# A recommender's product network: fp32 tables for the looked-up columns of tiles 0 and 1, and the last tile's sums rotated on TensorE

### Which function is being tuned?

```python
emb = tables[jnp.arange(F)[None, :], sparse]              # B x 32 x 64
Lz = jnp.einsum('bfe,dfe->bd', emb, Wz) + bz
inner = jnp.einsum('bie,bje->bij', emb, emb)              # 32 x 32
Lp_inner = jnp.einsum('bij,dij->bd', inner, Wpi) + bpi
s = emb.sum(axis=1)
outer = s[:, :, None] * s[:, None, :]                     # 64 x 64
Lp_outer = jnp.einsum('bij,dij->bd', outer, Wpo) + bpo
L1 = Lz + Lp_inner + Lp_outer + B1                        # 256 wide
h = jnp.tanh(jnp.concatenate([L1, dense], axis=1) @ W1 + b1)
h = jnp.tanh(h @ W2 + b2)
out = (h @ W3 + b3)[:, 0]
```

### What was edited?

Tiles 0 and 1 take their two table columns from the fp32 tables as they were loaded, by `fetch_exact`, with fp32 one-hot marks, and GpSimd gathers 30 columns for tile 0 too. The split into bf16 parts stays, with its pieces interleaved between the two engines and placed among the work on tile 0; the first step waits for it. The mirrored half of the outer weights is loaded within the first step, into the buffer of the fp32 tables, and added there; the second step waits for it. In the last tile TensorE rotates the sums by products with shifted unit matrices, in five rounds, instead of the way over DRAM; VectorE multiplies each round from PSUM, and the outer products stand before the inner ones.

```diff
...
-wpo_mirror = rot_pairs[:].rearrange("p a c n -> p (a c n)").rearrange("p (c n) -> p c n", n=D1)
+wpo_mirror = hot_raw[:].rearrange("p n a c -> p (n a c)")[:, 0:NR * D1].rearrange("p (c n) -> p c n", n=D1)
+turns_sb = hot_raw[0:E].rearrange("p n a c -> p (n a c)")[:, 0:NR * P].rearrange("p (c n) -> p c n", n=P)
+exact_one_hot = xg[:, 1].rearrange("p b f -> p (b f)")[:, 0:NH * C1 * TB].rearrange(
+    "p (n a b) -> p n a b", n=NH, a=C1)
...
+ROUNDS = [(c, min(c + 4, NR)) for c in range(0, NR, 4)]
+ps_rot = [ps_t, s_bank]
+HOT_TMP = [bank[:].rearrange("p c n -> p (c n)")[:, 0:HC] for bank in (ps_l1, ps_mlp, s_bank)]
+HOT_TMP.append(ps_hot[:, 3 * 512:3 * 512 + HC])
+PIECES = NH * C1
...
-    with sp.Fori(0, NT) as t:
...
+    rotate_sums(0)
+    sp.wait_ge(wpo_summed, SUM_STEPS)
+    sp.dma_start(turns_sb, turns).then_inc(turns_loaded, DMA_INC)
+    with sp.Fori(1, NT - 1) as t:
+        rotate_sums(t)
...
-            for c in (COLD[j] if t > 0 else range(j * CQ, (j + 1) * CQ)):
+            for c in COLD[j]:
...
-    def contract_inner(t):
+    def contract_inner(t, ends=False):
         for j in range(JW):
-            mm = nc.tensor.matmul(l1_out, gram[:, j, :], wpi_sb[:, j, :], start=False, stop=False)
+            mm = nc.tensor.matmul(l1_out, gram[:, j, :], wpi_sb[:, j, :], start=False,
+                                  stop=(ends and j == JW - 1))
...
+    def turn_sums(r):
+        pe.wait_ge(s_ready, NT)
+        if r >= 2:
+            pe.wait_ge(round_paired, r - 1)
+        lo, hi = ROUNDS[r]
+        for c in range(lo, hi):
+            k = P if c < NR - 1 else E
+            mm = nc.tensor.matmul(ps_rot[r % 2][0:k, c - lo, :], turns_sb[:, c, 0:k], s_twice[0:E, :],
+                                  start=True, stop=True)
+        mm.then_inc(s_turned, 1)
+    def contract_rounds(lo, hi):
+        for r in range(lo, hi):
+            pe.wait_ge(round_paired, r + 1)
+            for c in range(*ROUNDS[r]):
+                k = P if c < NR - 1 else E
+                nc.tensor.matmul(l1_out, pairs[0:k, c, :], wpo_sb[0:k, c, :], start=False, stop=False)
...
+    def fetch_exact(t, n):
+        pe.wait_ge(one_hot_ready, t * NH + n + 1)
+        for a in range(C1):
+            mm = nc.tensor.matmul(HOT_PS[n], exact_one_hot[:, n, a, :], hot_raw[:, n, a, :],
+                                  start=(a == 0), stop=(a == C1 - 1))
+        mm.then_inc(hot_fetched, 1)
...
     pe.wait_ge(id_loaded, 2 * DMA_INC)
-    for j in range(NQ):
-        transposes(0, 0, 1, j)
-    pe.wait_ge(hot_split, NH * C1)
+    spread_quotients(0)
+    pe.wait_ge(hot_loaded, NH * DMA_INC)
+    fetch_exact(0, 0)
+    transposes(0, 0, 1, 0)
+    fetch_exact(0, 1)
+    transposes(0, 0, 1, 1)
     spread_quotients(1)
-    for n in range(NH):
-        fetch_hot(1, n)
+    fetch_exact(1, 0)
+    transposes(0, 0, 1, 2)
+    fetch_exact(1, 1)
+    transposes(0, 0, 1, 3)
     pe.wait_ge(wz_loaded, DMA_INC)
     pe.wait_ge(wpi_loaded, DMA_INC)
+    pe.wait_ge(mlp_loaded, 6 * DMA_INC)
+    pe.wait_ge(hot_split, PIECES)
+    step(1, 1, 1, first=True)
     pe.wait_ge(wpo_summed, SUM_STEPS)
-    pe.wait_ge(mlp_loaded, 6 * DMA_INC)
-    step(1, 1, 1, first=True)
...
     layer1(t - 1)
-    contract_linear(t, parity, KQ, 2 * KQ)
+    contract_linear(t, parity, KQ, 3 * KQ)
+    layer2(t - 1)
     grams(t, parity, 0)
+    sum_halves(t)
+    layer3(t - 1)
     grams(t, parity, 1)
-    sum_halves(t)
-    layer2(t - 1)
-    contract_linear(t, parity, 2 * KQ, 3 * KQ)
-    layer3(t - 1)
+    pe.wait_ge(turns_loaded, DMA_INC)
+    turn_sums(0)
+    turn_sums(1)
+    contract_linear(t, parity, 3 * KQ, FH)
     grams(t, parity, 2)
-    contract_linear(t, parity, 3 * KQ, FH)
+    turn_sums(2)
+    turn_sums(3)
+    contract_rounds(0, 2)
+    turn_sums(4)
     grams(t, parity, 3)
+    contract_rounds(2, 5)
     grams_moved(t)
-    contract_inner(t)
-    contract_outer(t)
+    contract_inner(t, ends=True)
...
+    def take_high(i):
+        n, a = divmod(i, C1)
+        piece = HOT_TMP[i % 4]
+        dve.wait_ge(hot_high, n + 1)
+        dve.wait_ge(hot_in_psum, i + 1)
+        nc.vector.tensor_tensor(piece, piece, hot_tab[:, n, 0, a, :], ALU.subtract).then_inc(hot_left, 1)
+    def take_mid(i):
+        n, a = divmod(i, C1)
+        dve.wait_ge(hot_mid, i + 1)
+        dve.wait_ge(hot_left, i + 1)
+        nc.vector.tensor_tensor(hot_tab[:, n, 2, a, :], HOT_TMP[i % 4], hot_tab[:, n, 1, a, :],
+                                ALU.subtract).then_inc(hot_split, 1)
+    def split_pieces(lo, hi):
+        for i in range(lo, hi):
+            take_high(i)
+            take_mid(i - 2)
+    def add_mirror(lo, hi):
+        for i in range(lo, hi):
+            dve.wait_ge(wpo_loaded, DMA_INC)
+            dve.wait_ge(mirror_in_psum, i + 1)
+            both = wpo_sb[:, 2 * i:2 * i + 2, :].rearrange("p c n -> p (c n)")
+            nc.vector.tensor_tensor(both, both, ps_sum[i % 2][:].rearrange("p c n -> p (c n)"),
+                                    ALU.add).then_inc(wpo_summed, 1)
...
-            nc.vector.tensor_tensor(one_hot[:, n], ps_g[:, 0, n, :].unsqueeze(1).to_broadcast([P, C1, TB]),
+            marks = exact_one_hot if isinstance(t, int) and t < 2 else one_hot
+            nc.vector.tensor_tensor(marks[:, n], ps_g[:, 0, n, :].unsqueeze(1).to_broadcast([P, C1, TB]),
...
+    def pair_round(r):
+        lo, hi = ROUNDS[r]
+        k = P if hi < NR else E
+        dve.wait_ge(s_turned, r + 1)
+        nc.vector.tensor_tensor(pairs[0:k, lo:hi, :], ps_rot[r % 2][0:k, 0:hi - lo, :],
+                                s_twice[0:k].unsqueeze(1).to_broadcast([k, hi - lo, TB]),
+                                ALU.mult).then_inc(round_paired, 1)
...
         quarter_in(t, parity, 0)
         form_pairs(b)
+        if first:
+            add_mirror(0, 2)
         quarter_in(t, parity, 1)
         if not last:
...
         quarter_sum(t, parity, 1)
+        if first:
+            add_mirror(2, 6)
...
             pick_hot(t + 1, 1 - parity, 1)
+            if first:
+                add_mirror(6, SUM_STEPS)
...
     divide_hot()
+    next_quotients(0)
+    mark_hot(0)
+    take_high(0)
+    take_high(1)
+    split_pieces(2, 4)
     next_quotients(1)
     quarter_in(0, 0, 0)
+    pick_hot(0, 0, 0)
+    split_pieces(4, C1)
     quarter_sum(0, 0, 0)
-    split_hot(0)
     quarter_in(0, 0, 1)
+    pick_hot(0, 0, 1)
+    mark_hot(1)
+    split_pieces(C1, 10)
     quarter_sum(0, 0, 1)
-    split_hot(1)
-    for j in range(2, NQ):
-        quarter_in(0, 0, j)
-        quarter_sum(0, 0, j)
-    mark_hot(1)
-    for n in range(NH):
-        pick_hot(1, 1, n)
-    dve.wait_ge(wpo_loaded, 2 * DMA_INC)
-    for i in range(SUM_STEPS):
-        dve.wait_ge(mirror_in_psum, i + 1)
-        both = wpo_sb[:, 2 * i:2 * i + 2, :].rearrange("p c n -> p (c n)")
-        nc.vector.tensor_tensor(both, both, ps_sum[i % 2][:].rearrange("p c n -> p (c n)"),
-                                ALU.add).then_inc(wpo_summed, 1)
+    quarter_in(0, 0, 2)
+    pick_hot(1, 1, 0)
+    split_pieces(10, 13)
+    quarter_in(0, 0, 3)
+    pick_hot(1, 1, 1)
+    quarter_sum(0, 0, 2)
+    quarter_sum(0, 0, 3)
+    split_pieces(13, PIECES)
+    take_mid(PIECES - 2)
+    take_mid(PIECES - 1)
     dve.wait_ge(bias_step, 3)
...
     sum_quarters(NT - 1)
-    for g in range(NQ):
-        gram_lo(NT - 1, g)
-    form_pairs(NT - 1)
+    gram_lo(NT - 1, 0)
+    pair_round(0)
+    pair_round(1)
+    gram_lo(NT - 1, 1)
+    pair_round(2)
+    pair_round(3)
+    pair_round(4)
+    gram_lo(NT - 1, 2)
+    gram_lo(NT - 1, 3)
...
-    def halve_hot(n):
+    def high_parts(n):
         act.wait_ge(hot_loaded, NH * DMA_INC)
-        for a in range(C1):
-            i = n * C1 + a
-            if i >= 4:
-                act.wait_ge(hot_split, i - 3)
-            nc.scalar.copy(hot_tab[:, n, 0, a, :], hot_raw[:, n, a, :])
-            nc.scalar.copy(HOT_TMP[i % 4], hot_raw[:, n, a, :]).then_inc(hot_high, 1)
-            act.wait_ge(hot_left, i + 1)
-            nc.scalar.copy(hot_tab[:, n, 1, a, :], HOT_TMP[i % 4]).then_inc(hot_mid, 1)
+        nc.scalar.copy(hot_tab[:, n, 0], hot_raw[:, n]).then_inc(hot_high, 1)
+    def piece_to_psum(i):
+        n, a = divmod(i, C1)
+        if i >= 4:
+            act.wait_ge(hot_split, i - 3)
+        nc.scalar.copy(HOT_TMP[i % 4], hot_raw[:, n, a, :]).then_inc(hot_in_psum, 1)
+    def mid_part(i):
+        n, a = divmod(i, C1)
+        act.wait_ge(hot_left, i + 1)
+        nc.scalar.copy(hot_tab[:, n, 1, a, :], HOT_TMP[i % 4]).then_inc(hot_mid, 1)
+    def split_pieces(lo, hi):
+        for i in range(lo, hi):
+            piece_to_psum(i)
+            mid_part(i - 2)
+    def mirror_to_psum(lo, hi):
+        act.wait_ge(mirror_loaded, DMA_INC)
+        act.wait_ge(pairs_ready, 1)
+        for i in range(lo, hi):
+            if i >= 2:
+                act.wait_ge(wpo_summed, i - 1)
+            nc.scalar.copy(ps_sum[i % 2][:].rearrange("p c n -> p (c n)"),
```

(117 more changed lines are left out.)

### What did one profiled run look like?

How to read it: one execution, slowest core, us unless ns; L and a number is a source line. 1 busy time by engine, 2 the same in 40 slices (tenths; PEclk the granted TensorE clock), 3 DMA queues, 4 the chain that set the end, 5 groups by cost and what they waited for, 6 DMA issues and landing times.

```text
span 664.7 us, 10481 instructions
## 1 busy us (share of the span) xinstructions
PE 584.4 (88%) x3666; PEld 449.7 (68%) x3666; DVE 388.4 (58%) x896; ACT 353.0 (53%) x900; POOL 455.5 (69%) x486
## 2 busy tenths in 40 slices
PE   0101669999999999999999999999999999999987
PEld 0001266877778687868787786878687877868865
DVE  2255376665748475656657484757566565847270
ACT  0466165555637364645456473746464564737460
POOL 5777777777777777777777777777777777773000
PEclk9999979999999999999999999999999999999998
DMA  7953354553636363735536363637355463635030
GB/s 254 404 123 27 26 70 54 65 59 33 90 29 92 27 95 26 95 26 71 51 42 80 31 91 26 95 26 95 26 70 51 51 71 31 93 28 86 0 70 1
DMA packets 54825, 46.29 MB, mean 70 GB/s; under 512 B 9555, under 2 KB 46307, under 8 KB 54019
## 3 DMA queue, kind: packets, MB, share of 16 engines
q0 software_dynamic: 15424, 15.83, 28.1%
q1 hardware_dynamic: 39380, 30.21, 20.7%
HBM read 44.94 MB, written 1.06 MB: 69 GB/s over the span
## 4 chain that ended last, share of the span: by engine, by line
PE 83%; ACT 5%; DMA 5%; DVE 4%; issue 1%; POOL 1%; SPq 0%; DVEq 0%; ACTq 0%
PE ps_g L315 18%; PE ps_l L293 18%; PE ps_l L278 16%; PE ps_g L271 9%; PE ps_l L286 7%; PE ps_t L249 4%; PE ps_mlp L325 3%; DMA rot_pairs<-s_scratch 2%; PE ps_mlp L322 2%; ACT xg L637 1%; PE ps_s L256 1%; DVE ps_g L466 1%; DMA emb<-tables,raw 1%; PE ps_mlp L332 1%; ACT hot_tab L650 1%
## 5 line engine op out<-in xcount | busy, mean ns | idle before, releaser
L233 POOL DMA_INDIRECT emb<-tables,raw x482 | 455.3, 945 | 151.1 <-issue 145.7
L637 ACT COPY xg<-linT 64x256 f32<-64x256 f32 x256 | 162.4, 634 | 153.3 <-DVE linT L522 150.4
L422 DVE COPY gram<-ps_g 32x64 f32<-32x64 f32 x512 | 137.1, 268 | 42.8 <-PE ps_g L271 36.1
L422 ACT COPY gram<-ps_g 32x64 f32<-32x64 f32 x512 | 138.5, 270 | 31.4 <-PE ps_g L271 25.7
L315 PE MATMUL ps_g<-hot_tab,one_hot 128*128 128x448 bf16 x630 | 126.9, 358 | 6.4 <-DVE one_hot L501 6.4
L278 PE MATMUL ps_l<-wz_sb,linT 128*128 128x256 f32 x512 | 124.1, 385 | 0.0
L293 PE MATMUL ps_l<-wpo_sb,rot_pairs 128*128 128x256 f32 (+1 forms) x544 | 123.3, 382 | 0.5 <-DVE rot_pairs L544 0.5
L293 PEld LDWEIGHTS ps_l<-wpo_sb,rot_pairs 128*128 128x128 f32 (+1 forms) x544 | 100.7, 190 | 18.6 <-issue 5.3
L315 PEld LDWEIGHTS ps_g<-hot_tab,one_hot 128*128 128x128 bf16 x630 | 62.3, 99 | 63.4 <-DVE one_hot L501 7.1
L278 PEld LDWEIGHTS ps_l<-wz_sb,linT 128*128 128x128 f32 x512 | 92.2, 190 | 15.2 <-issue 3.3
L249 PE MATMUL ps_t<-id_sb,emb 128*128 128x128 f32 x256 | 40.4, 282 | 58.5 <-DMA emb<-tables,raw 30.0
(11 more groups left out here) (50 smaller groups left out, 279.0 us busy)
## 6 DMA issues: line engine op xcount, KB each, us to landing
rot_pairs<-s_scratch SPq DMA_DIRECT2D x16, 544.0 KB
rot_pairs<-s_scratch SPq DMA_DIRECT2D x16, 512.0 KB
emb<-tables,raw POOLq DMA_INDIRECT x482, 3.3
hot_raw<-hot_t SPq DMA_DIRECT2D x2, 1568.0 KB, 10.5
wpo_sb<-wpo_a SPq DMA_DIRECT2D x1, 2176.0 KB, 25.2
rot_pairs<-wpo_b SPq DMA_DIRECT2D x1, 2176.0 KB, 30.9
wz_sb<-wz_t SPq DMA_DIRECT2D x1, 2048.0 KB, 17.6
wpi_sb<-wpi_t SPq DMA_DIRECT2D x1, 1024.0 KB, 20.0
```

The source lines that it names most:

```text
L233: nc.gpsimd.indirect_dma_start(out=emb[:, parity, c, :], out_offset=None, in_=rows, in_offset=bass.IndirectOffsetOnAxis(ap=row_of[:, t * F ...
L422: last = copy(dst, src)
L637: last = nc.scalar.copy(xg[g * E:(g + 1) * E, parity, :, f0:f0 + KQ], src.rearrange("p k b -> p b k"))
```

### What were the times without the change?

| what | before |
|---|---|
| device time, median of 3 | 666.51 us (665.15 to 667.63) |
| profiled execution | 666.53 us, span 664.7 us |
| TensorE matmul busy | 584.4 us, 88% |
| GpSimd busy | 455.5 us, 69% |
| VectorE, ScalarE busy | 388.4 us, 353.0 us |
| mean granted TensorE clock | 0.991 |

### Did it help?

Change in run time: -1.5%.

| what | before | after |
|---|---|---|
| device time, median of 4 | 665.83 us | 655.53 us (655.41 to 657.04) |
| ratio, 95% interval | | 0.9849 (0.982 to 0.9878) |
| span of the profiled execution | 664.7 us | 653.7 us |
| TensorE matmul busy | 584.4 us, 88% | 606.5 us, 93% |
| mean granted TensorE clock | 0.991 | 0.974 |

The change is 1.5% faster, 10.3 us, where the forecast had 16.5. Three rows of the page of after, to be read as those of before: TensorE works from the second slice on, and the clock is lowered in slices 3, 4, 6 and 7, and as before in the last.

The account below looks back on a forecast made before the run. TensorE, gapless from the second step, and GpSimd's gathers beside it were taken to bound the kernel. Span 664.7 - 18 = 646.7 us, plus 1.8 outside and a little for new waits: 650 us, range 645 to 658.

Parts of the forecast that it names:

- the first step: From tile 0's sum_halves to the first outer products: 33 us with the mirrored weights inside, against 28 before; second step near 93.
- the tail: Last tile: DRAM way with its 7.29 us rotated load goes, seventeen rotation products come; counted as zero, give or take 2 us.
- new waits: Added after the span of 646.7 us: a little lost in new waits, beside 1.8 us outside the span, giving 650 us.
- The prologue's term: Start: interleaved split pieces at about 1.4 us of VectorE each; fourteen and the work on tile 0 end near 60 us.
- The bound by the gathers: Tile 15: GpSimd's last needed gather lands at 599.2 against the transpose at 617.19, so at most 18 us reach the end.

### Why was the prediction right, and where its sum was off?

The forecast was 650 us in a range of 645 to 658; measured were 655.53, so direction and range held, and the gain was 10.3 us instead of 16.5. The span was forecast at 646.7 us and was 653.7: 4.3 us of the difference come from the first step, and 2.7 from the tail. The 1.5 us that the forecast set aside for new waits cover a part of that.

**The main cause.** The prologue became 28.1 us shorter: TensorE sums the halves of tile 0 at 60.34 us instead of 88.42. The first step and its outer products gave back 14.4 us of it, and the remaining 13.7 reach the last tile unchanged, since TensorE has no gap in between. With the fetch for tile 1 alone put back behind the split the whole kernel took 665.44 us, ratio 0.9986: no gain left. With the pieces of the split one by one it took 662.38, ratio 0.9931. Undone one at a time, the fp32 fetch for tile 1 was worth 9.2 us of the start (69.55 against 60.34), about the 9.56 us that the bf16 products take behind the split; the interleaving of the split 6.4 (66.73); and taking the additions of the mirrored weights out of the prologue 5.8 (66.13). If these three add up, which no run shows, 6.7 us are left for the rest of the prologue, which no run took apart.

**The prologue's term was right, in part by luck.** "Near 60 us" was forecast, and 60.34 measured. But a piece of the split was put at 1.4 us, and is 1.07 in the trace; over fourteen pieces that is 4.6 us less, so the rest of the prologue took that much more than the forecast left for it.

**The first step is the term that was mis-sized.** It was given 33 us up to the outer products, 28 as before and 5 for the mirrored weights, and took 40.5. How the 5 us were found the forecast does not say. They match the additions alone, 4.5 us; left out was that the load of the mirrored weights now runs beside the rotated sums of tile 0. The load of these sums took 16.1 us instead of 9.0, VectorE stood idle for it 7.5 us, and behind it stand the one-hot marks that TensorE needs. With one seventeenth of the mirrored load the step took 33.1 us; without load and additions 28.6. So the load cost 7.4 us and the additions 4.5. In the 7.4 is a slower TensorE: the granted clock was 0.74 of full speed in the mean from 80 to 100 us, so a part of this stretch ran at the lower of its two levels. In it TensorE worked for 10.8 us and waited 8.8 us for the marks; the first one-hot products behind the wait took 5.95 us instead of the 3.97 of later steps, and the outer products after them 9.48 instead of 7.54. These 3.9 us were in no term. With the short load TensorE waited only 1.4 us for the marks, and the outer products still took 9.48, so which gap lowers the clock is left open.

**The bound by the gathers is real, but was not reached.** The forecast let 18 us through to the end, because the gathers of tile 15 come no earlier. Only 13.7 us arrived, so the bound did not act. Where the prologue or the step was made shorter it did: with the mirrored weights left out, loaded in part, or added ahead of the first step the outer products ended at 95.8, 101.3 and 101.1 us, and the times were 650.1, 649.5 and 649.7 us. A lead of 5.5 us between them gave nothing, and TensorE transposed the third quarter of tile 15 between 597.6 and 598.2 us in all three; 599.2 was the forecast for the landing.

**The tail was put at zero, and is 2.7 us longer.** The rotated load was on the chain of waits before, but most of TensorE's work ran beside it. From the third quarter of tile 15 to the end of its products TensorE was idle for 3.4 us before and for 1.3 after, but busy for 39.5 us instead of 35.1; the rotations are 4.2 of these (1.13 + 0.89 + 0.89 + 0.89 + 0.36). So 2.2 of the 2.7 us are work added for a wait that was mostly covered, and 0.5 lie in the layers behind. With the old tail put back the stretch from the third quarter to the end went from 50.2 to 47.8 us; 1.3 us of that are shown to be the tail's products, and 1.1 fell in the last layers, at another clock. The ratio went from 0.9849 to 0.9788. By the trace the part of the change in the last tile thus made the kernel slower, by 1.3 to 2.4 us; the two ratios say the same, but come from two chips, and their intervals only just stay apart.

**Moving the mirrored weights into the step lost time.** Put back ahead of the first step, with all else kept, the kernel took 649.73 us, ratio 0.9736 against 0.9849. The 5.8 us that the prologue saved were bought with 13.1 us in the step (40.5 against 27.4).

### What carries over to other kernels?

Before work is moved from a prologue into the first step, look at what the step's own chain waits for: a load that was free among the other loads was not free beside a transfer on which the step hung. Sum a gain up to the next engine that can bound (here the gathers on GpSimd, 18 us away by the forecast) and stop there. A wait on the chain is worth only the time in which the bounding engine has nothing else to do: here 2.2 us of idle time went, and 4.4 us of work came.

### What did the runs show of the hardware?

Two loads on two queues shared the DMA engines unevenly. From 60 to 82 us of the change the trace gives, by queue, packets, MB and share of the time of its 16 engines:

```profile
q1 hardware_dynamic: 2288, 1.15, 32.8%
q10 hardware_dynamic: 144, 2.23, 27.6%
```

The mirrored weights (q10) came in packets of 15 KB and landed in 10.8 us; the rotated sums, most of q1, came in packets of 0.5 KB and took 16.1 us, against 9.0 in the kernel before, without that neighbour. In the four kernels with that neighbour their load took between 15.6 and 18.7 us. From 64 to 75.3 us, with both under way, q10 held 53.7% of the engines' time and q1 18.4%, with 648 of its packets; the other 1496 that the trace counts came in the 6 us behind. The Trainium skill, "DMA: Bandwidth & Descriptors", section "Queues, rings and completion order", says that each DMA engine takes turns between the queues that have work for it, packet by packet; the trace agrees in so far as both queues moved packets in the same stretch and the one with the large packets held the engines longer. It does not show one packet for one, what the profile counts as a packet need not be what the page means, and no run here changed the size of the packets or took the mirrored load alone.
